# A macaron block with a selective scan: residuals, dt sum, first fill of chunk 7 and silu(gate) * up moved between engines

**Trace summary.** One profiled execution on the slowest core, in us unless ns is written; L12 is line 12 of the kernel. 1 busy time (PEld: TensorE's weight loads), 2 busy tenths in 40 slices (PEclk: granted clock), 3 DMA queues, 4 the chain that ended last, 5 costly groups with the idle time before them and its releaser, 6 DMA issues. The chain is left out here.

```text
span 805.8 us, 9317 instructions
## 1 busy us (share of the span) xinstructions
PE 581.8 (72%) x2903; PEld 444.9 (55%) x2903; DVE 719.3 (89%) x1031; ACT 524.9 (65%) x1159; POOL 564.2 (70%) x382
## 2 busy tenths in 40 slices
PE   2577777778676768586787777785878868766565
PEld 1254556656564657465665556574756646556443
DVE  7334989999999999999999999999999999989733
ACT  3545767677767666767767676768676667664443
POOL 4331869686868687877778687778787787767532
PEclk9968878889898979899898989798989989787766
DMA  3005142333231513233322315132233224330000
GB/s 82 1 7 184 56 144 99 118 100 119 87 131 55 170 53 123 101 107 118 105 68 89 135 54 168 54 118 100 107 112 107 76 79 146 112 118 15 7 7 20
DMA packets 30060, 73.54 MB, mean 91 GB/s; under 512 B 3291, under 2 KB 13628, under 8 KB 30012
## 3 DMA queue, kind: packets, MB, share of 16 engines
q1 hardware_dynamic: 29024, 72.53, 26.9%
q10 hardware_dynamic: 988, 0.43, 0.2%
HBM read 70.33 MB, written 2.62 MB: 91 GB/s over the span
## 5 line engine op out<-in xcount | busy, mean ns | idle before, releaser
L368 POOL TENSOR_TENSOR hC<-hs,BC 128x1024 f32<-128x1024 f32 x128 | 359.6, 2809 | 30.0 <-DVE hs L711 29.3
L711 DVE TENSOR_TENSOR_SCAN hs<-dA_ps,dBx 128x512 f32<-128x512 f32 x176 | 211.4, 1209 | 6.0 <-ACT dA_ps L463 5.7
L463 ACT ACTIVATE dA_ps<-dt,negA 128x255 f32<-128x255 f32 x352 | 151.8, 467 | 53.5 <-DVE hs L711 53.2
L878 PE MATMUL y_ps<-ident,hC 128*128 128x128 f32 x1024 | 146.2, 290 | 16.3 <-POOL hC L368 16.1
L691 DVE TENSOR_TENSOR dBx<-BC,dtx_ps 128x1024 f32<-128x1024 f32 x128 | 152.8, 1194 | 0.0
L878 PEld LDWEIGHTS y_ps<-ident,hC 128*128 128x128 f32 x1024 | 127.4, 151 | 30.2 <-POOL hC L368 20.7
L711 DVE TENSOR_TENSOR_SCAN hs<-dA_sb,dBx 128x512 f32<-128x512 f32 x80 | 110.0, 1407 | 0.0
L892 PE MATMUL f_ps<-wguT,xqT 128*128 128x352 f32 x64 | 35.8, 651 | 62.5 <-ACT xc L521 62.5
L360 POOL TENSOR_TENSOR x_xn<-x_q,x_sc 128x256 f32<-128x256 f32 (+1 forms) x22 | 18.2, 829 | 80.6 <-DVE x_q L617 80.6
L899 PE MATMUL f_ps<-ident,h_xn 128*128 128x128 f32 (+1 forms) x128 | 24.6, 303 | 63.8 <-ACT hqT L498 50.9
L920 PE MATMUL a_ps<-nT,inT 128*128 128x256 f32 x256 | 70.4, 437 | 0.0
(11 more groups left out here) (144 smaller groups left out, 1194.3 us busy)
## 6 DMA issues: line engine op xcount, KB each, us to landing
BC<-bc_rows SPq DMA_DIRECT2D x64, 1024.0 KB, 6.0
fx<-in_L_attn_x_dram SPq DMA_DIRECT2D x16, 128.0 KB, 2.1
out_dram<-yo SPq DMA_DIRECT2D x16, 128.0 KB, 1.9
bc_rows<-bc SPq DMA_DIRECT2D x16, 32.0 KB, 1.5
in_raw<-in_L_attn_in_proj_w_dram ACTq DMA_DIRECT2D x1, 256.0 KB
sg<-in_L_ffn_w_down_dram SPq DMA_DIRECT2D x1, 176.0 KB, 4.0
sg<-in_L_ffn_w_gate_dram SPq DMA_DIRECT2D x1, 128.0 KB, 3.6
sg<-in_L_ffn_w_up_dram SPq DMA_DIRECT2D x1, 128.0 KB, 3.9
```

The costliest lines, as they stand in the source:

```text
L368: nc.gpsimd.tensor_tensor(hC[b][:], hs[b][:], C.unsqueeze(2).to_broadcast([P, CN, NH, L]), ALU.mult).then_inc(S["hC_ok"], 1)
L463: last = nc.scalar.activation(dst[:, hh, 1:L], dt[p][:, hh, 1:L], ACT.Exp, scale=negA[:, hh, s:s + 1])
L711: nc.vector.tensor_tensor_scan(hs[s][:, j].rearrange(flat), dA.rearrange(flat), dBx[c % 2][:, j].rearrange(flat), 0.0, ALU.mult, ALU.add). ...
L878: last = nc.tensor.matmul(y_ps[:, t, hh * P:(hh + 1) * P], hC[c % RING][:, j, hh, t * P:(t + 1) * P], ident[:], is_transpose=True, start=F ...
```

**Timings so far.**

| | before |
|---|---|
| time, median of 3 runs | 808.57 us (806.52 to 808.81) |
| profiled execution: its own time, its span | 807.56 us, 805.8 us |
| VectorE (DVE) busy | 719.3 us (89%), 1031 instructions |
| TensorE (PE) matmuls busy | 581.8 us (72%), 2903 instructions |
| GpSimd (POOL) busy | 564.2 us (70%), 382 instructions |
| ScalarE (ACT) busy | 524.9 us (65%), 1159 instructions |
| granted TensorE clock, mean | 0.852 of full speed |

**Computes.**

```python
def fp4_quant_dequant(x):                       # blocks of 16 along the last dimension
    xb = x.reshape(shape[:-1] + (shape[-1] // BLOCK, BLOCK))
    scale = jnp.maximum(jnp.max(jnp.abs(xb), axis=-1, keepdims=True) / 6.0, 1e-12)
    idx = jnp.searchsorted(_MID, jnp.abs(xb / scale))
    return (_GRID[idx] * jnp.sign(xb / scale) * scale).reshape(shape)

def _L0_ffn_ref(x, w_gate, w_up, w_down):       # 128 -> 352 -> 128
    gate, y = fp4_linear(x, w_gate), fp4_linear(x, w_up)
    h = jax.nn.silu(gate) * y
    return fp4_linear(h, w_down)                # quantises h and w_down
...
        xz = x @ in_proj_w.T
        xi, z = jnp.split(xz, 2, axis=-1)
        xc = silu(causal depthwise conv of 4 taps of xi, + conv_b)
        xp = xc @ x_proj_w.T                    # dt_raw, B, C
        dt = jax.nn.softplus(dt_raw @ dt_proj_w.T + dt_proj_b)
        dA = jnp.exp(jnp.einsum('bld,dn->bldn', dt, A))
        dBx = (dt * x)[..., None] * B[:, :, None, :]
        # h = dA_t * h + dBx_t ; y = sum over n of h * C_t ; + x * D
        y = y * jax.nn.silu(z)
        return y @ out_proj_w.T
...
    x = x + 0.5 * _L0_ffn_ref(_layernorm(x, axis=-1), L0_ffn_w_gate, L0_ffn_w_up, L0_ffn_w_down)
    x = x + _L0_attn_ref(_layernorm(x, axis=-1), ...)
    x = x + 0.5 * _L0_ffn_ref(_layernorm(x, axis=-1), L0_ffn_w_gate, L0_ffn_w_up, L0_ffn_w_down)
```

**Change tried.** It does four things. The first is the residuals. Before, VectorE added the residual of the Mamba layer (`x2`) and the two of the feed-forward layers (`x1`, `yo`) while it read PSUM. Now TensorE adds x1 by a matmul with the identity and fx by one with twice the identity, each into the accumulation in PSUM, and ScalarE copies the sums out, with a scale of 0.5 for `x1` and `yo`. The second is that ScalarE's first fill of chunk 7 stands ahead of its copies of dt and xqT. The third is that TensorE's sum for dt stands ahead of the state sum of chunk 3. The fourth is silu(gate) * up: ScalarE no longer copies up to SBUF, and VectorE multiplies tile by tile from PSUM, for groups of four tiles spread between the scans of chunks 2 to 4, for groups of two at the old place. The matmuls of later tiles now wait for these products before they reuse the bank.

```diff
--- before.py
+++ after.py
@@ -90,6 +90,7 @@
         diagD = sb("diagD", [P, NH, P])
         negA = sb("negA", [P, NH, NS])
         minus_ident = sb("minus_ident", [P, P])
+        two_ident = sb("two_ident", [P, P])
         minus_half = sb("minus_half", [P, NT])
         minus_one = sb("minus_one", [P, NT])
         eps = sb("eps", [P, NT])
@@ -107,7 +108,6 @@
         x_m = sb("x_m", [P, NT, DM], BF16)
         xqT = sb("xqT", [P, NT * P])
         sg = sb("sg", [P, NT, FI])
-        up = sb("up", [P, NT, FI])
         h = sb("h", [P, NT, FI])
         h_am, h_sc, h_inv = (sb(f"h_{n}", [P, NT, HB]) for n in ("am", "sc", "inv"))
         h_xn, h_q = (sb(f"h_{n}", [P, NT, FI]) for n in ("xn", "q"))
@@ -161,7 +161,7 @@
         ident_z ident_ok zeros taps wq_amax wq_scd wq_inv wq_sc wq_norm wq_mag wq_t wq_round wq_ok wt_ps wt_sb
         dtw_ok a_exp const_ok half_ok w_zero
         f_bn f_stats f_var f_rstd f_neg f_shift f_norm x_amax x_scd x_inv x_sc x_norm x_mag x_t x_round x_quant
-        x_trans x_evac gu_ps g_evac u_evac h_ready h_amax h_scd h_inv h_sc h_norm h_mag h_t h_round h_quant
+        x_trans x_evac gu_ps g_evac u_evac h_amax h_scd h_inv h_sc h_norm h_mag h_t h_round h_quant
         h_trans h_evac down_ps f_res
         p_bn p_stats p_var p_rstd p_neg p_shift p_norm n_trans n_evac z_ps conv_ps xc_ok zs_ok bc_ps bc_ok bc_out
         dt_ps sp_abs sp_relu sp_exp sp_one sp_ln sp_lost dt_sum dt_ok dtx_ok
@@ -486,9 +486,8 @@
 
             def gate_up(k, t):
                 act.wait_ge(S["gu_ps"], tiles_before(k.i - 2) + (t - k.body[0] + 1))
-                g, u = gu_banks[(t - k.body[0]) % 2]
+                g, _ = gu_banks[(t - k.body[0]) % 2]
                 nc.scalar.activation(sg[:, t, :], g[:, 0:FI], ACT.Silu).then_inc(S["g_evac"], 1)
-                nc.scalar.copy(up[:, t, :], u[:, 0:FI]).then_inc(S["u_evac"], 1)
 
             def hidden_piece(k, q):
 
@@ -562,15 +561,29 @@
                         hidden_piece(k, q)
 
 
+                if k.tail:
+                    act.wait_ge(S["o_ps"], tails(i))
+                    nc.scalar.copy(fx[n][:, TS:NT, :], g_ps[:, 0:TS * DM].rearrange("p (t d) -> p t d", d=DM)
+                                   ).then_inc(S["x2_ok"], 1)
                 dA(k, 6, 0)
                 dA(k, 6, 1)
+                if k.end:
+
+                    ea, eb = k.end
+                    act.wait_ge(S["down_ps"], feeds(i - 3))
+                    if ea == 0:
+                        last = nc.scalar.activation(x1[(n + 2) % RING][:], f_ps[:, 0:TS, :], ACT.Copy, scale=0.5)
+                    if eb == NT:
+                        wait_past(act, "y_out", 16 * (i - 5))
+                        last = nc.scalar.activation(yo[n % 2][:], f_ps[:, TS:NT, :], ACT.Copy, scale=0.5)
+                    last.then_inc(S["f_res"], 1)
+                dA(k, 7, 0)
                 if k.prep:
                     act.wait_ge(S["dt_sum"], pr)
                     nc.scalar.copy(dt[1 - par][:], a_ps[:]).then_inc(S["dt_ok"], 1)
                 if k.head:
                     act.wait_ge(S["x_trans"], feeds(i - 1))
                     nc.scalar.copy(xqT[:, ha * P:hb * P], u_ps[:, ha * P:hb * P]).then_inc(S["x_evac"], 1)
-                dA(k, 7, 0)
                 if k.body:
                     magnitude(h_m[:, a:b], h_xn[:, a:b], "h", feeds(i - 2))
                 dA(k, 7, 1)
@@ -653,6 +666,7 @@
                     last = nc.vector.tensor_scalar(diagD[:, hh, :], ident[:], D_t[:, hh:hh + 1], None, ALU.mult)
                 last.then_inc(S["dtw_ok"], 1)
                 nc.vector.tensor_scalar(minus_ident[:], ident[:], -1.0, None, ALU.mult).then_inc(S["dtw_ok"], 1)
+                nc.vector.tensor_scalar(two_ident[:], ident[:], 2.0, None, ALU.mult).then_inc(S["dtw_ok"], 1)
                 dve.wait_ge(S["wt_sb"], NH)
                 for hh in range(NH):
                     nc.vector.tensor_scalar(dtT[:, hh, :], dtw_row[:], xpT[:, hh, 0:1], None, ALU.mult
@@ -712,6 +726,22 @@
                                              dBx[c % 2][:, j].rearrange(flat), 0.0, ALU.mult, ALU.add
                                              ).then_inc(S["scan_ok"], 1)
 
+            def h_late(k):
+
+                if k.body and k.body[1] - k.body[0] == TS:
+                    for q in range(TS):
+                        h_product(k, q)
+
+            def h_tile(k, q):
+                if k.body and k.body[1] - k.body[0] == NT:
+                    h_product(k, q)
+
+            def h_product(k, q):
+
+                t = k.body[0] + q
+                dve.wait_ge(S["g_evac"], tiles_before(k.i - 2) + (q + 1))
+                nc.vector.tensor_tensor(h[:, t, :], sg[:, t, :], gu_banks[q % 2][1][:, 0:FI], ALU.mult).then_inc(S["u_evac"], 1)
+
             def iteration(k):
                 i, n, pr = k.i, k.n, preps(k.i)
                 if k.start:
@@ -736,8 +766,10 @@
                     scales(x_am[:, a:b], x_sc[:, a:b], x_inv[:, a:b], "x", F)
                 scan_state(k, 1, 1)
 
+                h_tile(k, 0)
                 scan_state(k, 2, 0)
                 dBx_chunk(k, 3)
+                h_tile(k, 1)
                 if k.tail:
 
                     dve.wait_ge(S["y_acc"], chunks(i - 1, NC - 1))
@@ -746,17 +778,19 @@
                 scan_state(k, 2, 1)
 
                 scan_state(k, 3, 0)
+                h_tile(k, 2)
                 dBx_chunk(k, 4)
+                h_tile(k, 3)
                 scan_state(k, 3, 1)
 
                 scan_state(k, 4, 0)
                 dBx_chunk(k, 5)
                 scan_state(k, 4, 1)
+                h_late(k)
                 if k.body:
-                    dve.wait_ge(S["g_evac"], tiles_before(i - 2) + (bb - ba))
                     dve.wait_ge(S["u_evac"], tiles_before(i - 2) + (bb - ba))
-                    nc.vector.tensor_tensor(h[:, ba:bb], sg[:, ba:bb], up[:, ba:bb], ALU.mult).then_inc(S["h_ready"], 1)
-                    block_max(h_am[:, ba:bb], h[:, ba:bb], "h_ready", "h_amax", BF)
+                    nc.vector.tensor_reduce(h_am[:, ba:bb].rearrange("p t b -> p (t b)"), blocks(h[:, ba:bb]), AX.X, ALU.max,
+                                            apply_absolute_value=True).then_inc(S["h_amax"], 1)
 
                 scan_state(k, 5, 0)
                 dBx_chunk(k, 6)
@@ -776,23 +810,6 @@
 
                 scan_state(k, 6, 0)
                 dBx_chunk(k, 7)
-                if k.tail:
-
-                    dve.wait_ge(S["o_ps"], tails(i))
-                    nc.vector.tensor_tensor(fx[n][:, TS:NT, :], g_ps[:, 0:TS * DM].rearrange("p (t d) -> p t d", d=DM),
-                                            x1[(n - 1) % RING][:], ALU.add).then_inc(S["x2_ok"], 1)
-                if k.end:
-
-                    ea, eb = k.end
-                    dve.wait_ge(S["down_ps"], feeds(i - 3))
-                    if eb == NT:
-                        wait_past(dve, "y_out", 16 * (i - 5))
-                        last = nc.vector.scalar_tensor_tensor(yo[n % 2][:], f_ps[:, TS:NT, :], 0.5,
-                                                              fx[(n - 3) % RING][:, TS:NT, :], ALU.mult, ALU.add)
-                    if ea == 0:
-                        last = nc.vector.scalar_tensor_tensor(x1[(n + 2) % RING][:], f_ps[:, 0:TS, :], 0.5,
-                                                              fx[(n - 3) % RING][:, 0:TS, :], ALU.mult, ALU.add)
-                    last.then_inc(S["f_res"], 1)
                 scan_state(k, 6, 1)
                 if k.norm:
                     dve.wait_ge(S["f_res"], feeds(i - 3))
@@ -858,7 +875,7 @@
                 for q, (r, n) in enumerate(FCH):
                     turn(GATED + NH * TAPS + q + 1, [w_xn[:, 2 * NF * DM + r:2 * NF * DM + r + n]])
                 pe.wait_ge(S["wt_sb"], TURNED)
-                pe.wait_ge(S["dtw_ok"], NH + 2)
+                pe.wait_ge(S["dtw_ok"], NH + 3)
 
             def sum_states(k, c):
 
@@ -976,8 +993,10 @@
                     pe.wait_ge(S["y3_evac"], tails(i))
                     for t in range(TS):
                         for hh in range(NH):
-                            last = nc.tensor.matmul(g_ps[:, t * DM:(t + 1) * DM], y3T[:, hh, t * P:(t + 1) * P],
-                                                    opT[:, hh, :], start=(hh == 0), stop=(hh == NH - 1))
+                            nc.tensor.matmul(g_ps[:, t * DM:(t + 1) * DM], y3T[:, hh, t * P:(t + 1) * P],
+                                             opT[:, hh, :], start=(hh == 0), stop=False)
+                        last = nc.tensor.matmul(g_ps[:, t * DM:(t + 1) * DM], ident[:], x1[(k.n - 1) % RING][:, t, :],
+                                                start=False, stop=True)
                     last.then_inc(S["o_ps"], 1)
                 if k.end:
                     pe.wait_ge(S["h_evac"], (feeds(i - 3) - 1) * NF + 1)
@@ -990,12 +1009,13 @@
                     pe.wait_ge(S["h_evac"], feeds(i - 3) * NF)
                     for t in range(ea, eb):
```

(9 more changed lines are left out.)

**After the run.** The edit cost 2.8% of the run time.

| | before | after |
|---|---|---|
| time, median | 808.41 us (806.52 to 808.81, 4 runs) | 831.17 us (829.70 to 832.01, 4 runs) |
| ratio after / before | | 1.0284, 95% interval 1.0261 to 1.0308 |
| profiled execution: its time, its span | 807.56 us, 805.8 us | 829.70 us, 827.9 us |

A forecast was written before the change was run, and what follows sets the result against it. VectorE was taken to bound the steady part; per sequence -1.0 + 0.1 - 0.25 + 0.1 + 0.4 gave about -0.6 us, times fifteen -9 us. Forecast: 799 us, range 791 to 807.5, faster 0.75.

The forecast's parts named there:

- four products for one: On VectorE, four products from PSUM, about 1.7 us, replace one of 1.60 us over four tiles: 0.1 us lost per sequence.
- case for the other side: VectorE's products wait for TensorE's tiles in each sequence; late xqT delays magnitude and rounding 1.5 us more: about 814 us; slower 0.12.
- the sum of -0.6 us per sequence: All terms for one sequence: -1.0 + 0.1 - 0.25 + 0.1 + 0.4, about -0.6 us; times fifteen, -9 us.
- the residual adds: Three adds of 0.42 us removed from VectorE; spans overlap a little, so 1.0 us saved per sequence.
- the early fill: Early fill of chunk 7 removes VectorE's 0.43 us wait ahead of its first scan: about 0.25 us saved on average.
- a later dt: TensorE's residual passes, paid for by moving the state sum behind the dt sum, leave dt about 0.1 us later.
- the wait ahead of the rounding of h: VectorE reaches its rounding add about 1.2 us earlier, magnitude ends about 0.2 us later: a 0.4 us wait there.
- Start and end: At the kernel's start and end, where VectorE is not full, the change was to give nothing.

**Why the prediction was wrong.**

The prediction was 799 us, 791 to 807.5, and faster; the kernel takes 831.17 us instead of 808.41 and is slower by 2.8%.

**Main cause.** The product silu(gate) * up was moved to read up straight from PSUM, and ScalarE's copy of up, which had freed the two PSUM banks early, was dropped. In six of the sixteen sequences (three early, three late) the group beside the scan has two tiles, and its products stand after chunk 4 in VectorE's program. Until VectorE gets there, TensorE cannot write the next sequence's B/C projection into u_ps or its dt projection into a_ps; only the last sequence has no next one. In the trace TensorE waits for VectorE's product ahead of the B/C projection five times, 25.7 us in total, and the granted clock is at 0.50 of full speed when it goes on, so that the projection takes 1.88 us instead of 1.06; ScalarE's fill of chunk 5 and the dt chain come late behind it, and those five sequences take 225.6 us instead of 194.3. With a copy of up by ScalarE put back in groups of two alone, the product staying late and reading the copy, the kernel took 794.91 us instead of 831.17: 36 us, the whole of the loss and more. These two kernels differ neither in the place of the product nor in what was done to the residuals, so it is the held banks that cost the time.

The Trainium skill's page "PSUM — Partial Sum Buffer", section "Engine vs sequencer instructions", says that the queues of ScalarE and VectorE are strictly first in, first out, and that matmuls start and complete in program order. The trace agrees: with u_ps held, TensorE's state sum into y_ps, which needs neither bank and whose operand GpSimd had finished at 96.37 us, starts only at 102.20, behind the B/C projection, and ScalarE's fill for chunk 5 stands behind its copy of B and C.

**The step that failed.** The prediction costed the fourth part as a matter of VectorE's busy time: four products for one, 0.1 us lost per sequence, times fifteen. That the product now holds the bank stood in no term of the sum. The prediction took the timeline of one sequence of the middle for all. The diff said that groups of two are multiplied at the old place, and by the rule for a group's size six of the sixteen sequences are of that kind, five of them with another behind. The term stood at 1.5 us for the kernel and measured 36.7 us (831.17 against 794.42 us with the residuals, the fill and the dt sum moved and the product left as it was). Its own case for the other side had the right chain, TensorE and VectorE waiting for each other through the tiles, but it put the wait on the wrong side (VectorE waiting for TensorE) and in every sequence, and gave 814 us.

**What held.** For the middle, the sum of -0.6 us per sequence was near: the ten sequences took 431.7 us instead of 440.3, -0.86 each. The residuals, the fill and the dt sum moved, without the product, measured -12.8 us (794.42 against 807.18 for the kernel before beside it), against -11.2 us by the prediction's terms (-1.0 for the residual adds, -0.25 for the early fill, +0.1 for a later dt and +0.4 for the wait ahead of the rounding of h, times fifteen). Start and end changed by 0.5 us and 0.1 us in the kernel with all four changes, where nothing was forecast. Also as said, the wait ahead of chunk 7 went away and a wait of about 0.4 us came in its place ahead of the rounding of h: 0.46 us in the trace. The tile products in groups of four were worth nothing, as estimated: with them, and a copy in groups of two, 794.91 us; without them 794.42.

**Terms that were mis-sized.** dt was to come 0.1 us late; VectorE waits for it in seven of the ten middle sequences, 0.5 to 1.5 us each (with the product left as it was, in four of the ten and at most 0.8 us). The early fill was put at 0.25 us per sequence, the wait that was there before. It is worth much more once the residuals are gone from VectorE: with the residuals moved and the fill and the dt sum left in their old places the kernel took 810.03 us, 0.4% slower than before; with both moved, 794.42. Of this difference 8.5 us (between the traces) lie in the ten middle sequences. There the first kernel waits 1.31 us ahead of chunk 7 each time and the second never, and this wait is the fill's, since the fill stood behind ScalarE's copy of xqT, which did not start earlier. What each of the two moves brings was not measured apart, and the rest of the difference, in the other sequences and at the end, was not traced. A saving on the full engine moves its next wait forward; the wait's length in the profile of before (0.43 us) is only what is left after all the work ahead of it.

**Early places are no cure.** With the products of groups of two also placed early, after chunk 1 and after the multiplication of chunk 3, the kernel took 808.27 us. The bank is then free in time, but in four of these five shorter sequences silu(gate) comes 1.5 to 2.1 us after VectorE gets there, and VectorE waits with all scans behind it. With only the first product early it took 820.97 us in a single run. ScalarE's copy, an instruction of 0.45 us on an engine with room, makes both waits vanish.

**What to carry to other kernels.**

Taking out a copy from PSUM also moves the release of the bank to the consumer; before fusing, find what is written into that bank next, and ask where in the consumer's in-order program the reading stands. Cost a change in every shape of iteration that the schedule has, not in one from the middle: five of the sixteen sequences outweighed the rest here. A wait on TensorE can also cost more than its length, since the matmuls behind it ran at half the clock here. And when work leaves the full engine, look for the operand that it will reach too early: the residuals alone gained nothing until the fill and the dt sum behind them were moved forward.

**What the runs showed of the hardware.**

VectorE instructions on SBUF can be held up by GpSimd. With the residuals, the fill and the dt sum moved and the product left as it was, one rounding add of h took 2.66 us, where others of the same shape take 1.62 us (timeline, start and duration):

```profile
407.38 2.36 POOL L369 TENSOR_TENSOR hC<-hs,BC 128x1024 f32<-128x1024 f32 x1
408.56 2.66 DVE L628 SCALAR_TENSOR_TENSOR h_q<-h_m,h_xn 128x1408 f32<-128x1408 bf16 x1
```

GpSimd's product ends at 409.74, 1.18 us after VectorE's start; 1.18 and 1.62 make 2.8, close to the 2.66 shown. A tiny scaling of 32 columns took 1.92 us where it began 0.45 us after GpSimd's product, and ended with it. In the kernel before:

```profile
425.00 2.34 POOL L368 TENSOR_TENSOR hC<-hs,BC 128x1024 f32<-128x1024 f32 x1
425.45 1.92 DVE L604 TENSOR_SCALAR x_inv<-x_am 128x32 f32<-128x32 f32 x1
```

With the products of groups of two placed early, a scan that began 0.02 us after a product of GpSimd of 2.34 us took 3.40 us, where the scans of that shape mostly take about 1.2.

The Trainium skill's page "SBUF — State Buffer", section "Who interferes with whom", says that a VectorE instruction with two SBUF inputs contends with a GpSimd instruction that reads SBUF, that one in a two-port mode does too, and that one with at most one SBUF input outside those modes does not. The trace agrees where it can be seen: the scans that read their dA from SBUF took 1.43 us on average between 200 and 600 us in the kernel without the change to the product, those that read it from PSUM 1.21 us throughout. In the kernel with all four changes, with tile products between them, the same SBUF scans took 1.22 us on average, and the rounding add 1.84 us instead of 2.27 us in the kernel before. I had not reckoned with that. It offsets the waits on dt that I had put too low; that it comes from where the scans now fall against GpSimd's work is an inference from these means and was not tried by itself.
